# Gamma and beta read by VectorE from SBUF in place of PSUM copies, in a cross-attention kernel with layer norm

## What was changed

VectorE's `center` and `rescale` take gamma and beta from the tiles in SBUF that GpSimd also reads. The two ScalarE copies into PSUM and their semaphore are gone, and VectorE waits for the two loads itself. The two PSUM banks keep their use in the prologue.

```diff
--- before.py
+++ after.py
@@ -220,7 +220,6 @@
         key_done = sem("key_done")
         key_dots = sem("key_dots")
         own_ctx = sem("own_ctx")
-        norm_copied = sem("norm_copied")
         xT_turned = sem("xT_turned")
         xT_copied = sem("xT_copied")
         ctx_turned = sem("ctx_turned")
@@ -614,12 +613,6 @@
                     act.wait_ge(scales_done, 3)
                 if s % 2 == 1 and (s + 3) // 2 < PAIRS:
                     ctx_to_high((s + 3) // 2)
-                if s == 2:
-                    act.wait_ge(gamma_in, 16)
-                    act.wait_ge(qk_low, EC)
-                    act.activation(gamma_ps[:], gamma_all[:], ACT.Copy).then_inc(norm_copied, 1)
-                    act.wait_ge(beta_in, 16)
-                    act.activation(beta_ps[:], beta_all[:], ACT.Copy).then_inc(norm_copied, 1)
                 if y >= 0:
                     square(y, 1)
                     square(y, 2)
@@ -752,7 +745,7 @@
                         .then_inc(mean_done, 1)
 
             def center(b, j, nth):
-                dve.wait_ge(norm_copied, 2)
+                dve.wait_ge(gamma_in, 16)
                 if squares(b) == RJ:
                     dve.wait_ge(mean_done, RJ * (b - B + 3))
                     by = mean[:, B - 1 - b, j:j + 1]
@@ -760,16 +753,17 @@
                     dve.wait_ge(aggr_done, b + 1)
                     by = mean_var[:, b % 2, 0:1]
                 assert centers_before(b) < nth <= centers_before(b + 1)
-                dve.scalar_tensor_tensor(centre_buf(b)[:, j, :], obuf[:, b % ORING, j, :], by, gamma_ps[:],
+                dve.scalar_tensor_tensor(centre_buf(b)[:, j, :], obuf[:, b % ORING, j, :], by, gamma_all[:],
                                          ALU.subtract, ALU.mult).then_inc(centered, 1)
 
             def rescale(b, j):
+                dve.wait_ge(beta_in, 16)
                 dve.wait_ge(rstd_done, b + 1)
                 dve.wait_ge(centered, centers_before(b + 1))
                 if squares(b) == RJ:
                     dve.wait_ge(squares_done, squares_before(b + 1))
                 done = dve.scalar_tensor_tensor(obuf[:, b % ORING, j, :], centre_buf(b)[:, j, :],
-                                                rstd[:, b % 2, j:j + 1], beta_ps[:], ALU.mult, ALU.add)
+                                                rstd[:, b % 2, j:j + 1], beta_all[:], ALU.mult, ALU.add)
                 done.then_inc(dve_out if b < B - 2 else last_out[b - B + 2][j], 1)
 
             dve.memset(eps_all[:], EPS).then_inc(zeros_set, 1)
```

## The program it belongs to

```python
q = jnp.einsum('bte,ef->btf', emb, Wq) + bq
k = jnp.einsum('bml,le->bme', latent, Wk) + bk
v = jnp.einsum('bml,le->bme', latent, Wv) + bv
w = jnp.einsum('bte,bme->btm', q, k) * scale
w = jax.nn.softmax(w, axis=1)
pred = jnp.einsum('btm,bme->bte', w, v)
x = pred + emb
mu = jnp.mean(x, axis=-1, keepdims=True)
var = jnp.var(x, axis=-1, keepdims=True)
return (x - mu) * jax.lax.rsqrt(var + EPS) * gamma + beta
```

## Baseline

| | before |
|---|---|
| time, median of 3 (lowest to highest) | 211.57 us (211.44 to 211.72) |
| span of the profiled execution | 209.5 us |
| TensorE matmuls busy | 185.2 us, 88% |
| VectorE busy | 166.2 us, 79% |
| ScalarE busy | 161.7 us, 77% |
| GpSimd busy | 143.1 us, 68% |

### Its profile

The page is one execution under the profiler, slowest core; times in us unless marked ns, Lnnn a source line. Parts: engine busy times, 40 slices in busy tenths (PEclk is TensorE's granted clock), DMA queues, the critical chain, the costliest instruction groups (busy, mean ns, idle before and its releaser), DMA issues. The chain is left out here.

```text
span 209.5 us, 3310 instructions
## 1 busy us (share of the span) xinstructions
PE 185.2 (88%) x1003; PEld 117.6 (56%) x1003; DVE 166.2 (79%) x413; ACT 161.7 (77%) x334; POOL 143.1 (68%) x164
## 2 busy tenths in 40 slices
PE   6999989898999999999999999999999979995000
PEld 6899575455655666556565656565656545632000
DVE  0599965979989896969796979697969696988991
ACT  2656596687889798979897989798979787869720
POOL 1000000438977987898789878987898989899991
PEclk9999999999999999999999999999999999999855
DMA  6999991050316463646464545454555440404096
GB/s 210 294 385 296 244 365 41 0 202 0 145 58 228 172 252 155 228 172 225 178 227 175 228 175 213 188 221 181 202 202 211 191 200 3 200 2 202 0 371 230
DMA packets 9277, 39.14 MB, mean 187 GB/s; under 512 B 812, under 2 KB 2732, under 8 KB 5420
## 3 DMA queue, kind: packets, MB, share of 16 engines
q1 hardware_dynamic: 9260, 38.93, 51.5%
HBM read 22.15 MB, written 16.78 MB: 186 GB/s over the span
## 5 line engine op out<-in xcount | busy, mean ns | idle before, releaser
L965 POOL TENSOR_TENSOR obuf<-obuf,gamma_all 128x512 f32<-128x512 f32 x43 | 54.2, 1275 | 10.3 <-ACT obuf L546 10.1
L413 PE MATMUL s_ps<-xT,gT 128*120 128x512 f32 x128 | 58.5, 592 | 0.0
L970 POOL TENSOR_TENSOR obuf<-obuf,beta_all 128x512 f32<-128x512 f32 (+1 forms) x29 | 52.1, 1797 | 0.1
L513 ACT ACTIVATE xT<-xT_ps 128x512 f32<-128x512 f32 x64 | 34.6, 596 | 8.0 <-PE xT_ps L380 7.5
L380 PEld LDWEIGHTS xT_ps<-ident,xbuf 128*128 128x128 f32 x256 | 29.8, 140 | 12.0 <-issue 8.0
L413 PEld LDWEIGHTS s_ps<-xT,gT 128*120 128x120 f32 x128 | 22.9, 183 | 22.4 <-issue 19.5
L546 ACT ACTIVATE obuf<-obuf,shift,rstd 128x512 f32<-128x512 f32 x43 | 33.6, 820 | 1.2 <-POOL shift L997 1.2
L380 PE MATMUL xT_ps<-ident,xbuf 128*128 128x128 f32 x256 | 33.3, 273 | 0.9 <-ACT xT L513 0.9
L540 ACT ACTIVATE square_junk<-obuf,y_sum 128x512 f32<-128x512 f32 x46 | 32.9, 718 | 0.0
L399 PE MATMUL b_ps<-v_part,prob_part 120*128 120x512 f16 x90 | 24.3, 379 | 1.1 <-DVE obuf L738 1.1
L399 PE MATMUL a_ps<-v_part,prob_part 120*128 120x512 f16 x90 | 24.4, 379 | 0.9 <-DVE obuf L738 0.9
(11 more groups left out here) (147 smaller groups left out, 275.9 us busy)
## 6 DMA issues: line engine op xcount, KB each, us to landing
xbuf<-in_x SPq DMA_DIRECT2D x16, 1024.0 KB, 4.9
out<-obuf SPq DMA_DIRECT2D x14, 1024.0 KB, 3.9
out<-obuf SPq DMA_DIRECT2D x8, 256.0 KB, 3.2
ctx_nat<-in_ctx SPq DMA_DIRECT2D x4, 480.0 KB, 15.2
wq_nat<-in_L_xattn_Wq SPq DMA_DIRECT2D x2, 512.0 KB, 4.9
wk_nat<-in_L_xattn_Wk SPq DMA_DIRECT2D x1, 512.0 KB, 3.6
wv<-in_L_xattn_Wv SPq DMA_DIRECT2D x1, 512.0 KB, 11.4
bk_all<-in_L_xattn_bk SPq DMA_DIRECT2D x1, 256.0 KB, 7.9
```

Of the source, the lines that this page charges most:

```text
L413: mm = pe.matmul(s_ps[0:M, :], gT[:, b // 2 % 2, e, b % 2 * M:(b % 2 + 1) * M], xT[:, e, :], start=(e == 0), stop=(e == EC - 1))
L513: act.activation(xT[:, e, :].rearrange("p (j q) -> p j q", q=P), xT_ps[e % 2][:], ACT.Copy)\
L965: pool.tensor_tensor(obuf[:, b % ORING, j, :], obuf[:, b % ORING, j, :], gamma_all[:], ALU.mult)\
L970: pool.tensor_tensor(obuf[:, b % ORING, first:end, :], obuf[:, b % ORING, first:end, :], beta_all[:].unsqueeze(1).broadcast_to([P, end - f ...
```

## Forecast, written ahead of the run

TensorE was taken to bound the steady stages, of about 10.4 us, and VectorE with GpSimd the end. The sum was 211.6 + 2.6 + 2.5 + 0.5 - 0.7, about 216.5 us, range 211.5 to 222.5.

## Measured

| | before | after |
|---|---|---|
| time, median | 211.62 us (4 runs) | 221.44 us (4 runs, 221.38 to 223.41) |
| span of the profiled execution | 209.5 us | 221.6 us |
| VectorE busy | 166.2 us | 182.2 us |
| GpSimd busy | 143.1 us | 156.8 us |

A forecast was written before the change was run, and what follows sets the result against it.

The forecast's parts named there:

- taking turns at the end: Last four centrings: beside two or three GpSimd instructions of about 1.25 us, waiting for each other adds about 2.5 us.
- the stages: Steady stages: GpSimd loses some 1.3 us each, mostly slack; 0.2 us on each of 13 stages, 2.6 us.
- a saving of 0.7 us: Twelve centring and rescaling instructions at the end: without the PSUM operand, together about 0.7 us less.
- the way to 210.9 us: Rival for the whole kernel: VectorE and GpSimd don't exclude each other, only the 60 ns remain; faster 12%.
- The 60 ns: Each of 40 centring and rescaling instructions: some 60 ns shorter with SBUF instead of PSUM, from 744 against 681 ns.
- The three centrings before them: Three centrings ahead of the last four: taking turns with GpSimd adds about 0.5 us more.
- TensorE is idle in the last 13 us: End of the kernel: TensorE has no work in the last 13 us; VectorE with GpSimd sets the end.
- The two ScalarE copies are off the path: Early in the kernel: the two removed ScalarE copies lie off the path; no time was put on them.

## Review

### Why the prediction was right and wrong

The main cause of the 9.8 us is the one forecast: a VectorE instruction with two wide SBUF operands doesn't run beside a GpSimd instruction that reads SBUF. With GpSimd's products and additions replaced by memsets, the same VectorE instructions fell from means of 889 to 1,305 ns to 744 to 766 ns. The Trainium skill, SBUF — State Buffer, "Who interferes with whom", states that a VectorE instruction with two SBUF inputs contends with a GpSimd instruction that reads SBUF, and not with one that only writes it. Both agree with these rows. The Trainium skill, SBUF — State Buffer, "SBUF: two separate sides", says that of two such instructions the one that starts later fully blocks. Here a pair in turns takes 6.66 us / 4 = 1.67 us, where the two alone take about 0.67 and 1.26 us from start to start, 1.93 together, so the two spans still overlap by about a quarter of a microsecond.

What failed is the size of the sum: it put the loss at 4.9 us, and 9.8 us were measured. Two terms were sized too small, taking turns at the end (2.5 us forecast, 4.0 measured) and the stages (2.6 forecast, 4.1 to 4.6 measured). Two losses at the end were put at nothing (0.7 and 0.9 us), and a saving of 0.7 us didn't come. That 221.44 us lies inside the range of 211.5 to 222.5 us is owed to the width of the range.

- *The kernel gets slower, as the two engines exclude each other (slower 81%); if they don't, it takes 210.9 us.* The direction and the mechanism were right, and the way to 210.9 us is ruled out.
- *VectorE's instructions get 60 ns shorter without the PSUM operand, 0.7 us less at the end.* Wrong. The shortest with both operands in SBUF took 747 ns, the PSUM form 744 ns. The 60 ns came from another VectorE instruction of before, with both operands in SBUF and 681 ns. It multiplies by the constant 1.0, while these take a scalar for each partition. Two other instructions of before have the same shapes (120 partitions, one operand in PSUM, one of 16 bits in SBUF): the one with the constant 1.0 took 662 ns, the one with a scalar for each partition 748 ns. So the time goes with the form of the scalar, by these rows; it wasn't tried by itself.
- *GpSimd loses 1.3 us a stage, most of it slack, and each of 13 stages gets 0.2 us longer through the bank of the third residual sum, 2.6 us.* Mis-sized: the stages lost 4.6 us in the profiled execution, and 4.1 us in the kernel with the same code in the stages and PSUM kept for the last two sequences. In the stages up to 86 us 2.7 us were lost, as the centring came just behind the start of a 1.27 us product and TensorE then stood for the third sum's bank. The forecast looked at one late stage, where the centring came near the end of an addition. In the last ten stages GpSimd lost 0.84 us each and a stage 0.19 us. That this is the forecast 0.2 us is luck: there the third sum was in time, and the chain of waits went through GpSimd and ScalarE. How much the order matters is shown by the kernel with gamma alone in SBUF, which took 223.32 us against 211.09 and had TensorE stand 8.1 us for that bank.
- *At the end, taking turns adds 2.5 us to the four last centrings.* Mis-sized: 4.0 us. The forecast counted the two or three GpSimd instructions that lie beside the centrings in the timeline of before. A centring that waits is still there when the next GpSimd instruction comes, so all four had one to wait for.
- *The three centrings before them add 0.5 us.* Wrong: they took 2.08 us, where they took 2.06. The three rescalings behind them, which the sum left out, took 2.79 us in place of 2.06.
- *Nothing else at the end.* The sum had no term for what comes between the last maximum of the scores and those three centrings, and 0.9 us were lost there: 0.5 us as GpSimd's statistics came later and its shift took 0.53 us in place of 0.19 beside a centring, 0.4 us with TensorE's granted clock at 0.51. In all the end lost 5.8 us, not 2.3. With PSUM kept for the last two sequences alone the loss fell from 9.8 to 5.0 us, so the twelve instructions of the end carry about half of it.
- *TensorE is idle in the last 13 us.* Its last product in before ended at 193.4 us, 16 us before the end; no term hung on it.
- *The two ScalarE copies are off the path.* Nothing speaks against it: with the copies kept and gamma alone read from SBUF the kernel was slower still (223.32 us), so their absence isn't what costs. Their removal wasn't timed by itself.

### What to carry to other kernels

Where GpSimd works on SBUF beside VectorE, a copy of a constant operand in a free PSUM bank can be worth far more than it costs: here the kernel with two ScalarE copies of 512 columns, 0.6 us each and made once, took 9.8 us of 221 less. Look for instructions whose mean is well above their shortest with no idle time ahead of them; that is how such waiting showed here. To size it, don't lay the old timeline of one stage under the new one: a delayed instruction meets neighbours that it didn't meet before. In a series at the end, where no other engine has slack to give, each of four instructions cost 1.0 us more.

### What the runs showed that was not expected

- Two changes of the same kind were cheaper together than one of them: gamma alone in SBUF cost 12.2 us, beta alone 2.8, both 9.8.
- The waiting also falls on GpSimd's smallest instructions: the shift of three or fewer columns took up to 531 ns, where 192 is its median. ScalarE waits for that shift, and so starts later too.
- A PSUM operand made the VectorE instruction no slower than an SBUF operand (744 and 747 ns).
